# Squares for the q and k norms: from GpSimd on the bf16 copy to ScalarE on PSUM

## What was changed

The square is computed by ScalarE, from the PSUM bank, ahead of the copy of the same group; GpSimd's multiplication goes. The norm matmul waits for ScalarE's semaphore, and the copy no longer waits for GpSimd.

```diff
                     def emit_norm(e2):
-                        p.wait("tensor", PL, sq_pl[e2])
+                        p.wait("tensor", SC, sq_sc[e2])
...
                         if ec >= 2:
                             emit_norm(ec - 2)
                         p.wait("scalar", PE)
+                        p.op("scalar", lambda e_, b=bank, ec=ec: e_.activation(
+                            nsq[:, ec % 2, :], b.ap()[:, :], AF.Square), SC)
+                        sq_sc[ec] = SC.n
                         if staged:
                             p.wait("scalar", stq_sems[0])
                             p.wait("scalar", stk_sems[0])
-                            if ec >= 1:
-                                p.wait("scalar", PL, sq_pl[ec - 1])
                             dest = qstage[:, 0, :]
...
-                        p.wait("gpsimd", SC)
-                        p.wait("gpsimd", PE, norm_mm_pe.get(ec % 2, 0))
-                        p.op("gpsimd", lambda e_, d=dest, ec=ec: e_.tensor_tensor(
-                            nsq[:, ec % 2, :], d, d, ALU.mult), PL)
-                        sq_pl[ec] = PL.n
```

More of the change, by code:

```diff
@@ L648, in phase_a @@
                     stsems = stq_sems if kind == "q" else stk_sems
-                    sq_pl = {}
+                    sq_sc = {}
                     def emit_norm(e2):
-                        p.wait("tensor", PL, sq_pl[e2])
+                        p.wait("tensor", SC, sq_sc[e2])
                         if is_b:
```

## The program it belongs to

```python
x = x + attn_a(layernorm(x))   # q, k, v = x @ W^T; one causal attention, then w_o
x = x + ffn(layernorm(x))
x = x + attn_b(layernorm(x))   # 16 heads of 64, causal, residual and layer norm inside
x = x + ffn(layernorm(x))
# in both attentions
scores = q @ k^T / sqrt(d)     # causal mask
att = softmax(scores); ctx = att @ v
```

## The kernel as it stood

| | |
|---|---|
| median of 3 runs | 5619.94 us (5616.44 to 5623.76) |
| profiled execution | 5651.9 us; span of its slowest core, 7: 5650.3 us |
| busy in that span | PE 3471.7, PEld 1297.4, ACT 1824.0, DVE 1704.9, POOL 827.3 us |
| mean granted clock of the cores | 0.760 to 0.766 |
| first matmul group of line 683, last | 332.4 us, 2900.4 us |

### Profiler output for the unedited kernel

The page is one execution under the profiler, slowest core; times in us unless marked ns, Lnnn a source line. Parts: engine busy times, 40 slices in busy tenths (PEclk is TensorE's granted clock), DMA queues, the critical chain, the costliest instruction groups (busy, mean ns, idle before and its releaser), DMA issues.

```text
span 5650.3 us, 46555 instructions; the slowest of 8 cores (5588.1 to 5650.3 us)
## 1 busy us (share of the span) xinstructions
PE 3471.7 (61%) x14380; PEld 1297.4 (23%) x14380; DVE 1704.9 (30%) x3093; ACT 1824.0 (32%) x2421; POOL 827.3 (15%) x1208
## 2 busy tenths in 40 slices
PE   1256676556677755566554655665766766767772
PEld 1022222233444432222211111111112111211211
DVE  3222121233212222323212444434323232222226
ACT  0011111122222211111113334454555655656660
POOL 2112222100000002222222211111110110110110
PEclk9978778767777768888875666776777778778885
DMA  7532322211101012232221010101001101110100
GB/s 208 165 103 106 115 88 99 75 56 45 49 19 38 34 64 86 99 119 96 96 79 35 26 33 31 35 32 36 16 31 39 39 10 47 36 35 26 39 13 30
DMA packets 195299, 343.31 MB, mean 61 GB/s; under 512 B 64179, under 2 KB 93875, under 8 KB 195062
## 3 DMA queue, kind: packets, MB, share of 16 engines
q1 hardware_dynamic: 166886, 251.19, 13.4%
q0 software_dynamic: 28176, 89.15, 4.8%
HBM read 260.60 MB, written 75.50 MB: 59 GB/s over the span
## 4 chain that ended last, share of the span: by engine, by line
PE 35%; ACT 18%; DVE 17%; DMA 13%; issue 11%; POOL 4%; DVEq 0%; ACTq 0%; SPq 0%; POOLq 0%
ACT arena_b L1263 8%; PE pc L727 5%; PE psQ L1073 4%; PE pc L1236 4%; ACT k_sb L1263 4%; DMA q_scr<-arena_b 4%; PE psQ L683 4%; PE psQ L1256 3%; PE pc L1063 2%; DMA k_scr<-arena_b 2%; POOL arena_b L1272 2%; ACT arena_b L698 2%; DVE stat L814 2%; PE psQ L1308 2%; PE psQ L1313 2%
## 5 line engine op out<-in xcount | busy, mean ns | idle before, releaser
L1263 ACT ACTIVATE arena_b<-psQ,negC 128x1024 bf16<-128x1024 f32 x792 | 863.5, 1150 | 450.4 <-PE psQ L1256 398.2
L683 PE MATMUL psQ<-arena_b 128*128 128x512 bf16 x2048 | 589.4, 443 | 200.3 <-ACT arena_b L698 120.0
L1236 PE MATMUL pc<-arena_b,v_sb 128*65 128x512 bf16 x1584 | 552.5, 434 | 101.6 <-POOL arena_b L1272 101.2
L1256 PE MATMUL psQ<-arena_b 64*128 64x512 bf16 x1528 | 345.1, 443 | 299.6 <-ACT arena_b L1263 200.0
L1319 DVE COPY arena_f<-psQ 64x512 f32<-64x512 f32 x64 | 43.7, 683 | 1387.7 <-PE psQ L1308 1387.7
L1263 ACT ACTIVATE k_sb<-psQ,negC 128x1024 bf16<-128x1024 f32 x360 | 415.9, 1155 | 23.1 <-PE psQ L1256 22.9
L1272 POOL TENSOR_SCALAR_AFFINE_SELECT arena_b<-arena_b 128x512 bf16<-128x512 bf16 x352 | 207.5, 616 | 1138.7 <-ACT arena_b L1263 1133.9
L1073 PE MATMUL psQ<-arena_b,k_sb 128*128 128x256 bf16 x2176 | 336.2, 309 | 9.5 <-DMA arena_f<-x 9.5
L683 PEld LDWEIGHTS psQ<-arena_b 128*128 128x128 bf16 x2048 | 207.2, 109 | 540.7 <-issue 418.4
L531 DVE TENSOR_REDUCE nmax<-psQ 1x1 f32<-1x512 f32 x144 | 97.8, 679 | 724.3 <-PE psQ L664 384.4
L727 PE MATMUL pc<-arena_b 128*128 128x512 bf16 x1024 | 261.1, 423 | 88.5 <-DMA arena_b<-wvT_s 44.4
(11 more groups left out here) (179 smaller groups left out, 4156.4 us busy)
## 6 DMA issues: line engine op xcount, KB each, us to landing
arena_f<-x SPq DMA_DIRECT2D x64, 512.0 KB, 6.9
arena_f<-xs SPq DMA_DIRECT2D x64, 512.0 KB, 5.0
arena_b<-wkT_s SPq DMA_DIRECT2D x16, 1024.0 KB, 7.7
arena_b<-wqT_s SPq DMA_DIRECT2D x16, 1024.0 KB, 7.1
arena_b<-wvT_s SPq DMA_DIRECT2D x16, 1024.0 KB, 6.6
q_scr<-arena_b POOLq DMA_DIRECT2D x128, 128.0 KB, 2.1
xs<-arena_f POOLq DMA_DIRECT2D x32, 512.0 KB, 3.4
arena_b<-wkB_s SPq DMA_DIRECT2D x16, 1024.0 KB, 7.9
```

What stands on the lines that cost most here:

```text
L683: p.op("tensor", lambda e_, b=bank, ws=wslot, dc=dc, ec=ec: e_.matmul(b.ap()[:, :], wbuf[:, ws, dc % 4, ec * 128:(ec + 1) * 128], lnxT[:, ...
L1236: p.op("tensor", lambda e_, hh=hh, kc=kc, h=h, att=att, kcnt=kcnt: e_.matmul(pb[4 + hh].ap()[0:65, :], v_sbB[:, kc, h, :], att, start=(kc ...
L1256: p.op("tensor", lambda e_, b=bank, hh=hh, ks=kslots[ksl], koff=koff, pr=pr: e_.matmul(b.ap()[:, :], ks[hh * 64:(hh + 1) * 64, koff:koff + ...
L1263: p.op("scalar", lambda e_, ap=AP2[kc % 3], half=half: e_.activation(ap[:, :, :], psQ.ap()[:, half * 1024:(half + 1) * 1024], AF.Exp, bias ...
```

## A guess before measuring

Staged passes were taken as bound by the one staging buffer's stores, not PE or POOL. Gains of 130 and 10 us less 10 us gave about 130 us; with 15 us taken off, 5505 us, between 5465 and 5565.

## On the chip

Faster: a run takes 2.3% less time than it did.

The kernel takes 5495.71 us (median of 9 runs, 5487.17 to 5567.94) against 5622.46 us (10 runs): ratio 0.9773, 95% interval 0.9751 to 0.9795, about 127 us less. In some executions the cores of one half of the chip show a lower granted clock and the time is longer: medians and ranges include these, ratios and the gains in us worked out from them leave them out, and where a profile fell in one, the cores of the other half are read.

The account below looks back on a forecast made before the run.

Parts of the forecast that it names:

- the end of each pass: End of staged k and q passes: the last square needs only PSUM, so the norm matmul runs some 5.6 us sooner.
- The loop that I expected to stay: Staged passes: ACT's copy waits for the previous copy's store, 3.48 us from copy end to copy end; this stays.
- The strongest way to a slower kernel: Copies paced by PE: Square holds the bank 0.60 us longer; over all 256 evictions 154 us more, 5774 us; slower 0.04.
- The 24 passes with the staging buffer: q in both layers, k in the second: each pass gains 5.4 us at its end, 130 us in all.
- The 8 first-layer k passes: Unstaged k passes: of the norm matmul's 1.82 us wait for POOL about 1.2 us goes, 10 us in all.
- The Square ahead of the first copy: First eviction in 16 passes where ACT comes late because of the layer norm: 0.60 us lost each, 10 us.
- the 15 us taken off: Whole kernel: 15 us deducted from the gain, because less idle time of PE may be paid for in granted clock.
- one chain: End of a pass: the norm matmul starts sooner, and the weight load and the next pass move with it.

## Afterwards

### Why the prediction was right

Predicted were 5505 us, between 5465 and 5565; measured were 5495.71 us, 2.3% faster than before. The mechanism was the one that was forecast, the end of each pass; the smaller terms that were off nearly cancelled.

**The main cause.** In 24 of the 32 k and q passes ScalarE's bf16 copies wait for one another's stores through a single staging buffer. Before, the last square of a pass was read from the last copy: it stood behind the wait for the store, the copy, the issue of the next store and GpSimd's 1.05 us multiplication, and the next pass stood behind it. Now it needs only the PSUM bank and runs in ScalarE's waiting time, ahead of that copy. So the last norm matmul of a pass (the matmul with a column of ones that sums the squares) starts 0.67 to 0.81 us after the end of the seventh copy instead of 5.91 to 5.96 us: 5.2 us x 24 passes = 124 us. That this end of the pass is the cause was shown from two sides: with the squares of only the last two groups moved, the kernel was 118 us faster (ratio 0.9791); with the squares of the other six groups moved, it was as before (0.9984, 0.9958 to 1.0011).

**More the order than the engine.** ScalarE's Square takes 0.59 us where GpSimd took 1.05, but with the Square put behind the copy on ScalarE the gain was 44 us (ratio 0.9921), a third of the 127; the norm matmul then still came 1.23 us behind the start of the last copy. The other two thirds come from putting the Square ahead of that copy. The relief of GpSimd is worth some 9 us in the passes that store through the staging buffer, by the distances of the copies with only the first six squares moved, and the Square ahead of each pass's first copy took about as much.

**The loop that I expected to stay, stayed.** Copies follow one another every 3.53 to 3.62 us (3.50 to 3.65 before), because each goes through the copy (0.60 us), 0.53 us to the issue of its store and about 2.1 us from issue to landing (medians), and the next copy starts some 0.1 us later. The Trainium skill, DMA: Bandwidth & Descriptors, section "Anatomy of one DMA — SWDGE (gpsimd) path", gives a fixed part of about 2.0 us and 436 GB/s beyond it, by which a 128 KB store would take an estimated 2.3 us. The profile's median of 2.1 us is near it. The strongest way to a slower kernel, every bank held 0.60 us longer in passes paced by TensorE, needed copies paced by TensorE. In the 24 passes with the staging buffer the pace was the store's; in the other 8, whose copies do wait for TensorE, the copies stayed 2.17 us (before) and 2.18 us (after) apart, so there too the 0.60 us lengthened nothing.

**Term by term.** The 24 passes with the staging buffer were put at 5.4 us each, 130 us, and gave 5.24, 5.17 and 5.15 us in the three kinds, 124 us. The 8 first-layer k passes, which have no staging buffer, were put at 1.2 us each; the norm matmul came 1.98 us behind the start of the copy before and 0.25 us behind it after, with that copy starting 0.49 us later: 1.24 us, x 8 = 10 us. The Square ahead of the first copy was priced at 0.60 us in 16 passes behind k, 10 us; it cost 0.45 to 0.67 us there, 9 us, and 0.50 us more in the 14 passes behind a v pass, 7 us, which I had left out. Together that is 118 us, near the 120.9 by which the two projection stages became shorter. The step that was off is the 15 us taken off because less idle time of TensorE might be paid for in granted clock: nothing of it was seen. Stretches of the first layer's projections of core 7, before and after (us, busy time and count of PE, PEld, DVE, ACT and POOL, granted clock, DMA share, GB/s):

```profile
350.00:1000.00 650.00, 436.74 (x1695) 162.73 (x1694) 133.98 (x232) 103.97 (x183) 152.21 (x170) 0.79 0.29 102
```

```profile
350.00:1000.00 650.00, 463.01 (x1804) 173.94 (x1803) 128.56 (x234) 170.87 (x316) 34.58 (x64) 0.80 0.30 105
```

TensorE did 109 more matmuls in the same 650 us at a granted clock of 0.80 instead of 0.79, a mean between the levels of 1.2 and 2.4 GHz; over all cores it was 0.80 to 0.84 in this stretch, against 0.79 to 0.82 before. Over whole executions the mean granted clock of the runs in the ratios was 0.777, against 0.770 in 17 runs of the kernel before. That the forecast of 115 us less came as near as it did is partly luck: the 15 us for a clock that did not fall stood in for the 6 us that the passes with the staging buffer fell short and the 7 us left out.

**What the account had too simple.** The prediction told the end of the pass as one chain: the norm matmul, then the weight load of the next pass, then the next pass. Releasing that load some 8 us sooner, counted from the seventh copy, with the squares left on GpSimd, gained nothing that can be told from zero (ratio 0.9992, 0.9966 to 1.0018): the value projection no longer waited for its weights, but the store under the load took 6.08 us instead of 2.42, and the last copy, GpSimd's square and the norm matmul waited for it. Between k and q the next pass hangs on VectorE's maximum and the layer norm behind it, by the order of the instructions in the timeline (no run took these out): the first copy of the q pass stayed 13.29 us behind the norm matmul in the second layer, and there the early load only cost. The change escapes this: it too lets the load out under a store, the eighth's, which takes 5.66 us instead of 2.16, but nothing at the end of the pass waits for that one any more.

About 6 of the 127 us lie outside the projection stages, which became 120.9 us shorter; no code differs there, and I don't assign them.

### What to carry to other kernels

Where a pass ends in a short reduction, look at what its last input stands behind: if it is read from a staged copy, it inherits the whole wait of the staging buffer, and reading the accumulator instead takes it off. Here only the last two groups of a pass mattered: taking the squares of the other six from GpSimd gave nothing that can be told from zero. And before a large load is let out earlier, see which small store is then in flight and who waits for its landing.

### What the runs showed that I had not expected

A 128 KB store, 2.1 us in the median, takes 5.7 to 6.1 us from issue to landing when two loads of 1 MB were issued a few us before it: as much as the early load could save. The Trainium skill, DMA: Bandwidth & Descriptors, section "Queues, rings and completion order", says that each DMA engine takes turns packet by packet between the queues that have work. The delay agrees with that in kind; no run here shows the turns themselves. Two ScalarE instructions of 0.59 to 0.60 us each, from PSUM, start 0.49 to 0.50 us apart when the second waits for nothing (copy and Square at 739.75 and 740.25 with the change).
